# Two-layer graph attention: nodes of a group laid eight to a partition, adjacency packed from columns eight apart

### What is the reference?

```python
def _L0_gnn_ref(h, adj, W, a):
    Wh = h @ W
    e = (Wh @ a1)[:, None] + (Wh @ a2)[None, :]
    e = jax.nn.leaky_relu(e, negative_slope=ALPHA)
    scores = jnp.where(adj > 0, e, jnp.float32(NEG_INF))
    attention = jax.nn.softmax(scores, axis=1)
    return jax.nn.elu(attention @ Wh)

h = jnp.maximum(_layernorm(x, axis=-1), 0.0)
x = x + _L0_gnn_ref(h, adj, L0_gnn_W, L0_gnn_a)
h = jnp.maximum(_layernorm(x, axis=-1), 0.0)
x = x + _L1_gnn_ref(h, adj, L1_gnn_W, L1_gnn_a)   # the same, with h @ W.T
```

### Which lines change?

A node's place moves. Tile b*8+k now holds the nodes b*1024 + p*8 + k for p from 0 to 127, instead of 128 neighbours, so that the eight tiles of a group are, on each partition, one run of eight nodes: 2 KB of x, x1 or out, where it was eight pieces of 256 B. An adjacency slice takes rows eight apart (each piece of a row is as long as before), and the packing takes the 128 columns of its stationary operand eight apart in the slice, 16 bytes in bf16. Loads, stores and the general path follow the new order; sizes and counts of all work on the engines stay.

```diff
-        adj_t = adj.rearrange("(r p) (l w) -> r p l w", p=P, w=LW)
+        adj_t = adj.rearrange("(b p k) (l w) -> b k p l w", p=P, k=BIG, w=LW)
...
+        def by_block(rows):
+
+            return rows.rearrange("(b p k) f -> p b k f", p=P, k=BIG)
...
             def load_x(L, q0, q1):
-                src = src_of[L].rearrange("(t p) f -> p t f", p=P)
+                src = by_block(src_of[L])
+                span = QT // BIG
                 for q in range(q0, q1):
-                    sp.dma_start(xall[L][:, q * QT:(q + 1) * QT, :], src[:, q * QT:(q + 1) * QT, :]).then_inc(x_in[q], 16)
+                    sp.dma_start(xall[L][:, q * QT:(q + 1) * QT, :].rearrange("p (b k) f -> p b k f", b=span),
+                                 src[:, q * span:(q + 1) * span]).then_inc(x_in[q], 16)
...
-                sp.dma_start(x_tiles[L][:, :, :], src[:, bass.ds(g * gt, gt), :]).then_inc(xt_in, 16)
+                sp.dma_start(x_tiles[L][:, :, :].unsqueeze(1), src[:, bass.ds(g, 1)]).then_inc(xt_in, 16)
...
-                sp.dma_start(dst[:, bass.ds(g * gt, gt), :], y_tiles[L][:, :, :]).then_inc(y_stored, 16)
+                sp.dma_start(dst[:, bass.ds(g, 1)], y_tiles[L][:, :, :].unsqueeze(1)).then_inc(y_stored, 16)
...
                     pool.wait_ge(packed, s + 1)
-                    row = s // (BIG * STEPS) * BIG + s % BIG
-                    pool.dma_start(stream[:, s % RING, :], adj_t[row, :, s // BIG % STEPS, :]).then_inc(stage_in[s % RING], 16)
+                    pool.dma_start(stream[:, s % RING, :], adj_t[s // (BIG * STEPS), s % BIG, :, s // BIG % STEPS, :]).then_inc(stage_in[s % RING], 16)
...
                 for j in range(LT):
                     ins = nc.tensor.matmul(psum[:, 6 + k % 2, (j * BIG + r) * WPT:(j * BIG + r + 1) * WPT],
-                                           stream[:, step % RING, j * P:(j + 1) * P], pack_w[:, :],
+                                           stream[:, step % RING, :].rearrange("q (p k) -> q k p", k=LT)[:, j, :], pack_w[:, :],
                                            start=True, stop=True)
```

More of the change, by code:

```diff
@@ L400, in move @@
                 gg = g + L * LGROUPS[0]
-                gt = GTS[L]
-                src = src_of[L].rearrange("(t p) f -> p t f", p=P)
-                dst = dst_of[L].rearrange("(t p) f -> p t f", p=P)
+                src, dst = by_block(src_of[L]), by_block(dst_of[L])
                 if not (isinstance(g, int) and gg == 0):
@@ L426, in general, with row_tile @@
                 sp.wait_ge(gen_d_stored[L], 16)
[L427 to L431, removed]
-                        settled(sp)
[L433 to L442, removed]
+                with sp.Fori(0, TILES // BIG) as b:
+                    with sp.Fori(0, BIG) as k:
+                        r = b * BIG + k
+                        def row_tile(rows):
+                            return rows.rearrange("(b p k) f -> b k p f", p=P, k=BIG)[bass.ds(b, 1), bass.ds(k, 1)].rearrange(
+                                "b k p f -> (b k p) f")
+                        sp.dma_start(x_gen, row_tile(src_of[L])).then_inc(gen_x_in[L], 16)
+                        for c in range(LC):
+                            sp.wait_ge(gen_masked[L], r * LC + (c + 1))
+                            settled(sp)
+                            sp.dma_start(adj_chunk, adj_t[bass.ds(b, 1), bass.ds(k, 1), :, c, :].rearrange("b k p w -> (b k p) w")
+                                         ).then_inc(gen_in[L], 16)
+                            sp.dma_start(d_row, d_dram[L:L + 1, c * LW:(c + 1) * LW].to_broadcast((P, LW))
+                                         ).then_inc(gen_in[L], 16)
+                        sp.wait_ge(gen_y[L], r + 1)
+                        settled(sp)
+                        sp.dma_start(row_tile(y_general[L]), y_gen).then_inc(gen_y_stored[L], 16)
+                        sp.wait_ge(gen_y_stored[L], (r + 1) * 16)
+                        settled(sp)
@@ L478, in _ @@
             sp.wait_ge(finish_step, (LGROUPS[0] + LAST) * FINISH)
-            sp.dma_start(x_tiles[1][:, :, :], src_of[1].rearrange("(t p) f -> p t f", p=P)[:, LAST * GTS[1]:TILES, :]
-                         ).then_inc(xt_in, 16)
+            sp.dma_start(x_tiles[1][:, :, :], by_block(src_of[1])[:, LAST]).then_inc(xt_in, 16)
             for h in range(2):
-                t0 = LAST * GTS[1] + h * TAIL
                 sp.wait_ge(tail_y, h + 1)
-                sp.dma_start(dst_of[1].rearrange("(t p) f -> p t f", p=P)[:, t0:t0 + TAIL, :],
+                sp.dma_start(by_block(dst_of[1])[:, LAST, h * TAIL:(h + 1) * TAIL],
                              y_tiles[1][:, h * TAIL:(h + 1) * TAIL, :]).then_inc(y_stored, 16)
@@ L897, in general @@
                             link(nc.vector.tensor_scalar(score, adj_chunk, 0, None, ALU.is_gt), c * 5)
-                            link(nc.vector.tensor_tensor(masked_d, score, d_row, ALU.mult), c * 5)
+                            link(nc.vector.tensor_tensor(masked_d.rearrange("q (p k) -> q p k", k=LT),
+                                                         score.rearrange("q (p k) -> q p k", k=LT),
+                                                         d_row.rearrange("q (k p) -> q p k", k=LT), ALU.mult), c * 5)
                             link(nc.vector.tensor_scalar(score, score, FAR, -FAR, ALU.mult, ALU.add), c * 5)
@@ L1293, in general @@
                             ins = nc.tensor.transpose(psum[:, k // 4, (k % 4) * P:(k % 4 + 1) * P],
-                                                      scores[c][:, k * P:(k + 1) * P], ident[:, :])
+                                                      scores[c].rearrange("q (p k) -> q k p", k=LT)[:, k, :], ident[:, :])
                         ins.then_inc(gen_turned[L], 1)
```

### What did one profiled run look like?

One profiled execution on the slowest core, in us unless ns is written; L12 is line 12 of the kernel. 1 busy time (PEld: TensorE's weight loads), 2 busy tenths in 40 slices (PEclk: granted clock), 3 DMA queues, 4 the chain that ended last, 5 costly groups with the idle time before them and its releaser, 6 DMA issues.

```text
span 1322.4 us, 47568 instructions
## 1 busy us (share of the span) xinstructions
PE 1142.1 (86%) x20810; PEld 1107.7 (84%) x20810; DVE 1202.2 (91%) x2079; ACT 1116.2 (84%) x1347; POOL 318.6 (24%) x520
## 2 busy tenths in 40 slices
PE   2739999989988999898999752999899999999997
PEld 2529988889888998888989642999899989999997
DVE  6699989989899898998999869989999999999997
ACT  2287998988988898798898746999999999999995
POOL 4345445544445454444430000000000000000000
PEclk9759999999999999999999985999999999999999
DMA  9999999999999999999993020000101010000001
GB/s 170 213 221 209 210 216 210 208 216 210 215 209 209 214 209 215 204 209 215 198 203 76 17 59 0 2 27 2 35 2 34 2 35 10 26 15 22 18 3 25
DMA packets 126831, 158.46 MB, mean 120 GB/s; under 512 B 58912, under 2 KB 59040, under 8 KB 126624
## 3 DMA queue, kind: packets, MB, share of 16 engines
q0 software_dynamic: 73728, 134.25, 54.6%
q1 hardware_dynamic: 52896, 21.11, 6.9%
HBM read 285.25 MB, written 4.26 MB: 219 GB/s over the span
## 4 chain that ended last, share of the span: by engine, by line
PE 36%; DVE 23%; DMA 21%; issue 7%; ACT 4%; POOL 1%; DVEq 0%; ACTq 0%; SPq 0%
PE psum L1334 33%; DMA stream<-in_adj_dram 20%; DVE toggle L989 5%; DVE work L994 5%; DVE work L958 4%; DVE stream L728 2%; ACT stream L593 2%; PE psum L1226 2%; DVE toggle L971 2%; ACT toggle L576 2%; PE psum L1314 1%; POOL stream L670 1%; PE psum L1248 0%; ACT sums L593 0%; DVE work L826 0%
## 5 line engine op out<-in xcount | busy, mean ns | idle before, releaser
L576 ACT ACTIVATE toggle<-s_row,steep_d 128x1024 uint8<-128x1024 f32 x907 | 962.9, 1160 | 83.8 <-PE psum L1334 83.0
L1334 PE MATMUL psum<-parts_d,toggle 128*128 128x130 f16 x8192 | 974.6, 222 | 55.2 <-DVE work L994 54.6
L1334 PE MATMUL psum<-parts_g,work 128*128 128x130 f16 x8192 | 973.7, 221 | 0.0
L1334 PEld LDWEIGHTS psum<-parts_d,toggle 128*128 128x128 fp8e4 x8192 | 800.2, 98 | 63.2 <-DVE work L994 57.0
L1334 PEld LDWEIGHTS psum<-parts_g,work 128*128 128x128 fp8e4 x8192 | 807.9, 99 | 6.7 <-issue 1.9
L670 POOL DMA_DIRECT2D stream<-in_adj_dram x512 | 317.3, 638 | 352.7 <-PE psum L1226 335.6
L989 DVE TENSOR_TENSOR toggle<-work,toggle 128x1024 int32<-128x1024 int32 x256 | 311.5, 1217 | 17.6 <-ACT toggle L576 14.7
L994 DVE TENSOR_TENSOR work<-work,toggle 128x1024 int32<-128x1024 int32 x256 | 311.1, 1215 | 0.8
L728 DVE TENSOR_SCALAR stream<-stream 128x1024 bf16<-128x1024 bf16 x512 | 209.6, 423 | 57.7 <-DMA stream<-in_adj_dram 56.3
L958 DVE TENSOR_SCALAR work<-words 128x1024 uint16<-128x1024 uint16 (+1 forms) x512 | 188.4, 420 | 0.9 <-PE psum L1334 0.8
L1226 PE MATMUL psum<-pack_w,stream 128*128 128x8 bf16 x4096 | 128.7, 167 | 43.5 <-DVE stream L728 41.1
(11 more groups left out here) (134 smaller groups left out, 319.9 us busy)
## 6 DMA issues: line engine op xcount, KB each, us to landing
stream<-in_adj_dram POOLq DMA_DIRECT2D x512, 256.0 KB, 16.2
s_row<-s_scratch SPq DMA_DIRECT2D x16, 512.0 KB, 5.8
toggle<-in_x_dram SPq DMA_DIRECT2D x4, 512.0 KB, 6.8
x_tile<-in_x_dram SPq DMA_DIRECT2D x8, 256.0 KB, 17.6
x_scratch<-y_tile SPq DMA_DIRECT2D x8, 256.0 KB, 15.6
stream<-x_scratch SPq DMA_DIRECT2D x4, 512.0 KB, 5.6
stream<-x_scratch SPq DMA_DIRECT2D x8, 256.0 KB, 4.4
out_dram<-stream SPq DMA_DIRECT2D x7, 256.0 KB, 2.6
```

The source lines that it names most:

```text
L576: ins = nc.scalar.activation(tog[L][:, c % TOG, j, :], row, ACT.Relu, scale=STEEP, bias=steep_d[:, t:t + 1])
L1334: ins = nc.tensor.matmul(psum[:, bank, COLS[third]:COLS[third + 1]], mask.bitcast(FP8), parts[e][:, t, :, :].rearrange("p k h -> p (k h)") ...
```

### How fast was the old version?

| | |
|---|---|
| median of 3 runs | 1325.66 us (1324.46 to 1326.06) |
| the profiled execution | 1324.15 us, span 1322.4 us, mean granted clock 0.95 |
| busy share of the span | PE 86%, DVE 91%, ACT 84%, POOL 24% |
| chain that ended last | PE 36%, DVE 23%, DMA 21% (stream<-in_adj_dram 20%) |
| packets under 512 B | 58,912 of 126,831 |
| packing matmuls | 4096, the first at 20.6 us, the last at 707.5 us |

### What did the forecast say?

The prediction took the adjacency stream to bound the first layer, closely followed by TensorE, which would become the bound. It summed 1325.7 + 38 (longer packing stretch) - 6 (gain at the start) to about 1358 us, range 1304 to 1445.

### Did it help?

The edit cost 3.7% of the run time.

The kernel became slower: 1374.67 us median of 4 runs (1369.56 to 1378.41) against 1325.06 us for the kernel before (1323.65 to 1326.06), a ratio of 1.0373 with a 95% interval of 1.0329 to 1.0416. The profiled execution took 1371.26 us, its span is 1369.5 us.

The account below looks back on a forecast made before the run.

Parts of the forecast that it names:

- Slower, with TensorE as the new bound: First layer: packing's strided weight load makes TensorE the bound at 106 per 100; chance of slower 0.55.
- The strided load at twice the packed one: Packing matmuls, first layer: if the weight load doubles, some 600 per 100 us need 15 us more.
- The spare time of TensorE, 8.7 us per 100: First layer: TensorE is busy 91.26 of 100 us, leaving 8.7 us free for longer packing.
- A few us left from the earlier start: Start of the kernel: a few us of the DMA gain remain there, taken as 6 us off the sum.
- The worth of the layout where it counts: First layer, on the adjacency stream's path: larger x and x1 pieces plus an earlier stream start give 15 to 18 us.
- The relief of the DMA engines: x and x1 transfers: 2 KB pieces instead of 256 B cost about 14 us of engine time instead of 27.
- the 2 to 5 us of an earlier start: Start of the adjacency stream, 14.3 us behind the load of x: an earlier start counted within the 15 to 18 us.

### Why was the prediction right on the direction and the mechanism, and what it mis-sized?

The cause of the loss is the weight load of the packing matmuls, those that pack the adjacency slices into words. Their 128 columns lie 16 bytes apart after the change, and the pitch of these matmuls (start of one to start of the next) rose from 25 to 60 ns, which made TensorE the bound of the first layer in place of the adjacency stream. With this one expression put into the kernel before and nothing else, it took 1372.28 us in one run; with this one expression taken out of the kernel after, it took 1314.68 us (median of 4) against 1325.78 for the kernel before.

Point by point:

- **Slower, with TensorE as the new bound: right.** The prediction forecast 1358 us in a range of 1304 to 1445, with a chance of 0.55 for slower; measured were 1374.67 us. It took the weight load as the cost of a packing matmul from the pitch of 25 ns, since only eight columns stream. With the columns apart that held: the recorded load grew from 97 to 168 ns and the pitch with it, while the eight columns that stream stayed. Whether the load also set the 25 ns of the packed columns, no run separates.
- **The strided load at twice the packed one: too small.** This term of the sum was an assumption, as no row showed a strided load. The pitch grew 2.4 times, 25 to 60 ns. The term gave 15 us more work for each 100 us; at some 600 packing matmuls per 100 us and 35 ns each it was 21 us.
- **The spare time of TensorE, 8.7 us per 100 from its busy 91.26 before: too small as well, which partly made up for it.** In the window from 100 to 650 us 379 slices were issued instead of 411, so the work of 100 us came to take 108.4. Of the 21 us added, about 12.6 were therefore absorbed. Together the two mistakes made the stretch up to the last packing matmul 50.8 us longer (707.5 to 758.3) where the prediction had 38. With the measured pitch and 8.7 us of room it would have had about 75; that the forecast came within 17 us is in part luck.
- **A few us left from the earlier start: wrong.** The prediction took 6 us off for a gain that remains. The first adjacency slice is indeed issued at 11.45 us instead of 14.27. But the first packing matmul starts at 20.4 us instead of 20.6: until then VectorE is busy with the mean and the variance of x, and converts the first slice at 19.89 us. The old layout with the strided load was no slower (1372.28 us in one run) than the new layout with it (1369.56 to 1378.41), so no gain shows once TensorE is the bound.
- **The worth of the layout where it counts: right in sign, a little large.** The prediction put it at 15 to 18 us. With the packing's columns put back side by side (packed weights), the layout saves 11.1 us (ratio 0.9928, interval 0.9909 to 0.9948, or 7 to 12 us). In the window from 100 to 650 us, 420 slices were issued instead of 411. The relief of the DMA engines was sized well: with packed weights the queue of x and y fell from 5.4% to 3.1% of the engines, 12.7 us of the window, where the prediction had 13 (27 to 14). What was too much are the 2 to 5 us of an earlier start, which did not reach the packing: it starts at 20.5 us there.

The two traces account for most of the spare time that the busy share hid, the 3.9 us per 100 between 8.7 and 12.6. First, the records count the tail of a burst's last matmul as busy, although the next matmul can already start. In the kernel before, the matmul behind the packing burst of 403.07 us is the first line here; in the kernel after, the one behind the burst whose record runs from 406.60 to 408.66 us is the second, and it starts inside that record:

```profile
404.31 0.23 PE L1334 MATMUL psum<-parts_d,toggle 128*128 128x130 f16 x1 [0.29 <-DVE work L994]
...
408.51 0.22 PE L1342 MATMUL psum<-parts_d,toggle 128*128 128x130 f16 x1
```

One packing matmul of the kernel before lasts 0.17 us in the records, against a pitch of 25 ns, so the recorded wait of 0.29 us was about 0.44. With 60 such waits of TensorE in the 550 us, that is an estimate of 1.6 us per 100. Second, the granted clock of TensorE from 200 to 600 us was 0.97 to 0.98 before and 0.98 to 1.00 after; 2% of some 90 busy us is an estimate of 1.8 us per 100.

The lower bytes per second of the kernel after (192 to 200 GB/s from 100 to 690 us, 207 to 212 before) are no sign of a slower transfer. The landing time tells this apart: a slice landed in 6.3 us instead of 16.1, so the queue was emptier, not slower. With the weight columns of the packing put back side by side, the same rows eight apart came in at 215 GB/s.

### What carries over to other kernels?

A layout that makes pieces in memory longer moves a stride to somewhere else; look who reads with it, and price that reader by its pitch, not by the length of its record (201 ns here, at a pitch of 60). With few moving columns the weight load can set the pitch of a matmul: with eight, it stayed at 25 ns up to 4 bytes between the weight's columns, grew by a third at 8 and to 2.4 times at 16. When two limits lie within a tenth of each other, a gain on one is worth at most the distance to the other, and a loss on the second is felt only beyond its idle time: the third more at 8 bytes, 33 us over all packing matmuls, left the time at 1326.11 us in one run.

### What did the runs show of the hardware that was not expected?

The cost of a strided weight load does not begin with the first stride, nor grow in proportion: the pitches are 25, 25, 33 and 60 ns for 2, 4, 8 and 16 bytes between bf16 columns, and the mean recorded loads 97, 97, 118 and 168 ns. The SBUF page of the Trainium skill ("SBUF — State Buffer", section "Door 1: The DMA port swizzle (why `[64,N]` ≈ `[32,N]`)") says that "how far you can stride for free depends on dtype: 4 fp32, 8 bf16, 16 int8". Read as the step from element to element, the measured pitch of 60 ns at 8 bf16, and of 33 ns at half of that, decides against it for weight loads.
